# Moving one more edge tile per superstep off GpSimd, with shorter per-superstep work on VectorE and ScalarE

**Profile.** One profiled execution on the slowest core, in us unless ns is written; L12 is line 12 of the kernel. 1 busy time (PEld: TensorE's weight loads), 2 busy tenths in 40 slices (PEclk: granted clock), 3 DMA queues, 4 the chain that ended last, 5 costly groups with the idle time before them and its releaser, 6 DMA issues.

```text
span 2001.2 us, 54157 instructions
## 1 busy us (share of the span) xinstructions
PE 1329.2 (66%) x7933; PEld 1190.6 (59%) x7933; DVE 1361.0 (68%) x6581; ACT 1032.3 (52%) x7302; POOL 1427.9 (71%) x1529
## 2 busy tenths in 40 slices
PE   2377877667666676676666767666667577566676
PEld 1375666556565665665556656566566566565565
DVE  6874267767667676676676766766767667677674
ACT  5643245645545556455455564554555545545553
POOL 7777777777777777777677677777776777767761
PEclk7698889888887888887978977878778878897888
DMA  9635643443433434433334344343343433433431
GB/s 340 227 106 161 181 123 111 122 124 111 121 117 106 118 105 115 120 107 115 109 109 121 102 119 118 106 116 115 108 117 101 122 114 108 119 106 114 118 102 41
DMA packets 115792, 245.84 MB, mean 123 GB/s; under 512 B 30673, under 2 KB 65202, under 8 KB 115456
## 3 DMA queue, kind: packets, MB, share of 16 engines
q0 software_dynamic: 72320, 197.53, 34.2%
q1 hardware_dynamic: 41876, 39.05, 6.2%
q10 hardware_dynamic: 1260, 6.40, 0.8%
HBM read 230.05 MB, written 12.81 MB: 121 GB/s over the span
## 4 chain that ended last, share of the span: by engine, by line
DVE 39%; issue 31%; DVEq 9%; PE 8%; ACT 8%; DMA 2%; ACTq 2%; SPq 1%
DVE early L1248 15%; DVE M L1141 7%; DVEq L1267 5%; ACT early L935 5%; PE p_sum L709 4%; DVE here L1130 4%; DVE acc L1234 3%; DVE typ_comp L1117 2%; DVEq L1243 2%; DVE acc L1311 2%; PE p_out L656 2%; ACTq L930 1%; ACT y_nt L835 1%; DVE bn_g L1074 1%; DMA early<-h_table 1%
## 5 line engine op out<-in xcount | busy, mean ns | idle before, releaser
L587 POOL DMA_INDIRECT gath<-h_table,src_now x1441 | 1362.2, 945 | 511.0 <-issue 423.6
L709 PE MATMUL p_sum<-M,gath 128*128 128x128 f32 x6400 | 976.3, 323 | 342.7 <-DVE M L1141 236.7
L709 PEld LDWEIGHTS p_sum<-M,gath 128*128 128x128 f32 x6400 | 936.0, 235 | 389.3 <-DVE M L1141 266.3
L935 ACT COPY early<-hT 128x2 f32 x6720 | 666.2, 190 | 446.1 <-issue 437.4
L1248 DVE TENSOR_TENSOR early<-hT,p_wide 128x2 f32<-128x2 f32 x4032 | 482.1, 158 | 155.7 <-issue 155.7
L1141 DVE TENSOR_TENSOR M<-here,p_wide 128x192 f32<-128x192 f32 x1076 | 309.0, 349 | 9.3
L1234 DVE TENSOR_TENSOR acc<-acc,p_sum 128x256 f32 x269 | 111.9, 416 | 176.4 <-PE p_sum L709 175.3
L656 PE MATMUL p_out<-basis_sb,acc 128*128 128x256 f32 (+1 forms) x784 | 180.4, 384 | 19.6 <-DVE acc L1234 19.3
L1130 DVE TENSOR_TENSOR here<-dloc,p_wide 128x192 f32<-128x192 f32 x269 | 94.1, 350 | 145.8 <-issue 145.7
L656 PEld LDWEIGHTS p_out<-basis_sb,acc 128*128 128x128 f32 (+1 forms) x784 | 148.4, 191 | 46.9 <-issue 26.0
L829 ACT ACTIVATE rstd_nt<-mv_nt,eps_sb 128x1 f32<-128x1 f32 (+1 forms) x49 | 14.4, 295 | 285.0 <-DVE mv_nt L1050 279.6
(11 more groups left out here) (112 smaller groups left out, 658.5 us busy)
## 6 DMA issues: line engine op xcount, KB each, us to landing
gath<-h_table SPq DMA_DIRECT2D x2688, 1.0 KB
gath<-h_table,src_now POOLq DMA_INDIRECT x1441
hT<-in_x SPq DMA_DIRECT2D x8, 768.0 KB, 10.3
h_table<-hT ACTq DMA_DIRECT2D x8, 768.0 KB, 7.4
x_nt<-in_x SPq DMA_DIRECT2D x48, 128.0 KB, 2.2
h_nt<-h_table SPq DMA_DIRECT2D x48, 128.0 KB, 3.2
early<-h_table SPq DMA_DIRECT2D x48, 128.0 KB, 3.6
out<-y_nt SPq DMA_DIRECT2D x48, 128.0 KB, 2.0
```

What stands on the lines that cost most here:

```text
L587: pool.indirect_dma_start(to, None, table, bass.IndirectOffsetOnAxis(ap=index, axis=0)).then_inc(semaphore, 16)
L709: last = nc.tensor.matmul(p_sum[j % MS][:, half * P:(half + 1) * P], rows_at(s, j)[:, t, half * P:(half + 1) * P], M[:, j % MS, t, :, :].r ...
L935: done = nc.scalar.copy(gT[i][:, :, e:e + 1], hT[:, :, bass.ds(at[k], 1)])
```

**Starting point.**

| | before |
|---|---|
| median of 3 runs | 2004.69 us (2004.55 to 2009.66) |
| profiled execution | 2003.46 us, span 2001.2 us |
| busy share of PE, PEld, DVE, ACT, POOL | 66%, 59%, 68%, 52%, 71% |
| granted TensorE clock, mean | 0.832 |
| indirect fetches of h rows on POOL (L587) | 1441, 1362.2 us busy, 945 ns each |
| column copies on ACT (L935) | 6720, 666.2 us busy |
| column copies on DVE (L1248) | 4032, 482.1 us busy |
| clearing of the end of `acc` on DVE (L1311) | 24, one per superstep, first start 129.2 us, last start 1958.7 us |
| chain that ended last, by engine | DVE 39%, issue 31%, DVEq 9%, PE 8%, ACT 8%, DMA 2%, ACTq 2%, SPq 1% |

**Reference program.**

```python
W = jnp.einsum('rb,bio->rio', comp, basis)
h_all = jnp.einsum('ni,rio->nro', node_feats, W)          # node_feats is h
msgs = h_all[src, edge_types]
agg = jax.ops.segment_sum(msgs, dst, num_segments=node_feats.shape[0])
rgcn_out = agg + node_feats @ loop_w + h_bias
h = jax.nn.gelu(rgcn_out + node_feats, approximate=False)
...
return (h - mu) * jax.lax.rsqrt(var + LN_EPS) * ln_gamma + ln_beta
...
x = x + _L0_gnn_ref(h, src, dst, edge_type_8, ...)
```

**Modification.** In the loop, five tiles instead of four are copied by columns: VectorE does two of them (8 chunks instead of 6), ScalarE three (12 instead of 10), and GpSimd fetches 60 tiles instead of 61. The address registers of three copies are made ahead of those three copies. `M` of a group is one operation instead of four, and so is `typ_comp`. The loads of the eleven window offsets are no longer checked against bounds one by one. ScalarE clears the end of `acc` in VectorE's place. ScalarE's square root and its scaling for the node tiles stand apart, with chunks between them; VectorE's and TensorE's steps for the second node tile come one group earlier, and VectorE's last step one group later than its norm. SyncE loads the next superstep's node rows right behind each store. The loops on SyncE, GpSimd, TensorE, ScalarE and VectorE get a hint for their back edge. The diff, cut to its core:

```diff
@@ -57,21 +57,28 @@
     AW = 2 * STEP + 2 * WIN
     SETTLED = 4
     SETTLED_LAST = 1
-    APART = 3
+    APART = 2
     assert SETTLED_LAST == 1 and LAST_G > 3
     COL0 = 3
     BUILD = COL0 - 1
     SP_TILE = (8, GT - 1)
-    COL_TILES = ((6, GT - 1), (7, GT - 1), (10, GT - 2), (10, GT - 1))
+    COL_TILES = ((5, GT - 2), (5, GT - 1), (8, GT - 2), (9, GT - 1), (10, GT - 1))
     OFF_POOL = (SP_TILE,) + COL_TILES
     ROW_B = 4 * D
     LOADS = 32
     CHUNKS = P // LOADS
 
 
-    DVE_CHUNKS = [(0, c) for c in range(CHUNKS)] + [(2, 0), (2, 1)]
-    ACT_CHUNKS = [(1, c) for c in range(CHUNKS)] + [(2, 2), (2, 3)] + [(3, c) for c in range(CHUNKS)]
+    DVE_TILES, ACT_TILES = (0, 3), (1, 2, 4)
+    DVE_CHUNKS = [(i, c) for i in DVE_TILES for c in range(CHUNKS)]
+    ACT_CHUNKS = [(i, c) for i in ACT_TILES for c in range(CHUNKS)]
+    TURNS = ((4, (0, 1)), (7, (2,)), (8, (3,)), (10, (4,)))
+    NEV = len(TURNS)
+    NCT = len(COL_TILES)
+    FUSE = 3
     NDC, NAC = len(DVE_CHUNKS), len(ACT_CHUNKS)
+    assert sorted(i for _, tiles in TURNS for i in tiles) == list(range(NCT))
+    OFF = 16
     STAGES = 5
     GS = 9
     BACK = 6
@@ -483,13 +490,10 @@
 
             def list_columns(s):
 
-                sp.dma_start(col_dve[0:1, 0:P], edges(s, COL_TILES[0], 0, P)).then_inc(s_colsd, 16)
-                sp.dma_start(col_dve[0:1, P:P + 2 * LOADS], edges(s, COL_TILES[2], 0, 2 * LOADS)).then_inc(s_colsd, 16)
-                sp.dma_start(col_act[0:1, 0:P], edges(s, COL_TILES[1], 0, P)).then_inc(s_colsa, 16)
-                sp.dma_start(col_act[0:1, P:P + 2 * LOADS],
-                             edges(s, COL_TILES[2], 2 * LOADS, 2 * LOADS)).then_inc(s_colsa, 16)
-                sp.dma_start(col_act[0:1, P + 2 * LOADS:2 * P + 2 * LOADS],
-                             edges(s, COL_TILES[3], 0, P)).then_inc(s_colsa, 16)
+                for n, i in enumerate(DVE_TILES):
+                    sp.dma_start(col_dve[0:1, n * P:(n + 1) * P], edges(s, COL_TILES[i], 0, P)).then_inc(s_colsd, 16)
+                for n, i in enumerate(ACT_TILES):
+                    sp.dma_start(col_act[0:1, n * P:(n + 1) * P], edges(s, COL_TILES[i], 0, P)).then_inc(s_colsa, 16)
 
             def fetch_rows(s):
 
@@ -514,31 +518,30 @@
                 sp.dma_start(stage_h[k % STAGES][0:rows, :], h_table[k * P:k * P + rows, :]).then_inc(s_hld[k % STAGES], 16)
 
             with sp.If(windows):
+                for q, rows in PAIR:
+                    sp_load_nt(sp, q, q * P, rows)
                 sp_load_nt(sp, REST, NPAIR * STEP, REST_N)
                 sp.wait_ge(s_rtab, 16)
+
+                def store_and_load(s):
+
+                    for q, rows in PAIR:
+                        sp_store_nt(sp, q, s - 1, s * STEP - STEP + q * P, rows)
+                        sp_load_nt(sp, q, s * STEP + q * P, rows)
+
                 for s in range(1, COL0):
-                    for q, rows in PAIR:
-                        sp_load_nt(sp, q, s * STEP - STEP + q * P, rows)
                     for k in range(BLOCKS):
                         if s == (BUILD - 1 if k < STAGES else BUILD):
                             load_block(k)
-                    for q, rows in PAIR:
-                        sp_store_nt(sp, q, s - 1, s * STEP - STEP + q * P, rows)
-                    for q, rows in PAIR:
-                        sp.wait_ge(s_out[q], s * 16)
-                with sp.Fori(COL0, S_LAST) as s:
+                    store_and_load(s)
+                with nc.Fori(COL0, S_LAST, engines=[mybir.EngineType.SP], hint_back_edge=True) as s:
                     list_columns(s)
                     list_rows(s)
-                    for q, rows in PAIR:
-                        sp_load_nt(sp, q, s * STEP - STEP + q * P, rows)
                     hold(sp, s_agg, s * SG - SG + (SP_TILE[0] + 1))
                     fetch_rows(s)
-                    for q, rows in PAIR:
-                        sp_store_nt(sp, q, s - 1, s * STEP - STEP + q * P, rows)
-                    for q, rows in PAIR:
-                        hold(sp, s_out[q], s * 16)
-
-                sp_node_tiles(sp, S_LAST - 1, (S_LAST - 1) * STEP, PAIR)
+                    store_and_load(s)
+                for q, rows in PAIR:
+                    sp_store_nt(sp, q, S_LAST - 1, (S_LAST - 1) * STEP + q * P, rows)
                 sp_store_nt(sp, REST, 0, NPAIR * STEP, REST_N)
             with sp.Else():
                 sp.wait_ge(g_zeroed, 1)
@@ -733,18 +733,17 @@
 
             def turn_before(s, j):
 
-                if j == COL_TILES[0][0] - 1:
-                    hold(pe, s_cold, (s - COL0) * NDC + CHUNKS)
-                    turn_columns(0, 0)
-                if j == COL_TILES[1][0] - 1:
-                    hold(pe, s_cola, (s - COL0) * NAC + CHUNKS)
-                    hold(pe, s_ev, (s - COL0) * 3 + 1)
-                    turn_columns(1, 0)
-                if j == COL_TILES[2][0] - 1:
-                    hold(pe, s_cold, (s - COL0) * NDC + NDC)
-                    hold(pe, s_cola, (s - COL0) * NAC + NAC)
-                    turn_columns(2, 0)
-                    turn_columns(3, 1)
+                for n, (at, tiles) in enumerate(TURNS):
+                    if j == at:
+                        for i in tiles:
+                            if i in DVE_TILES:
+                                hold(pe, s_cold, (s - COL0) * NDC + CHUNKS * (DVE_TILES.index(i) + 1))
+                            else:
+                                hold(pe, s_cola, (s - COL0) * NAC + CHUNKS * (ACT_TILES.index(i) + 1))
+                        if n:
+                            hold(pe, s_ev, (s - COL0) * NEV + n)
+                        for place, i in enumerate(tiles):
+                            turn_columns(i, place)
 
             def superstep(s, groups):
                 first = isinstance(s, int) and s == 0
@@ -911,6 +914,10 @@
                 nc.scalar.copy(acc[:, :, 0:STEP], acc[:, :, STEP:2 * STEP]).then_inc(s_shift, 1)
                 act.wait_ge(s_shift, s * 3 + 4)
                 nc.scalar.copy(acc[:, :, STEP:AW - STEP], acc[:, :, 2 * STEP:AW]).then_inc(s_shift, 1)
+                act.wait_ge(s_shift, s * 3 + 5)
+                nc.scalar.activation(acc[:, :, AW - STEP:AW],
+                                     ones[:, 0:1].unsqueeze(2).to_broadcast([P, KB, STEP]),
+                                     ACT.Copy, scale=0.0).then_inc(s_shift, 1)
 
             def keep_blocks():
 
@@ -924,13 +931,16 @@
             def copy_columns(s, first, last):
 
                 if first == 0:
-                    hold(act, s_colsa, (s - COL0) * 48 + 48)
+                    hold(act, s_colsa, (s - COL0) * (16 * len(ACT_TILES)) + 16 * len(ACT_TILES))
                 for n in range(first, last):
                     i, c = ACT_CHUNKS[n]
                     _, at = nc.values_load_multi_w_load_instructions(
                         col_act[0:1, n * LOADS:(n + 1) * LOADS], engines=[mybir.EngineType.Activation], min_val=0,
                         max_val=N - 1, skip_runtime_bounds_check_because="the copy that uses it checks its own bounds")
                     for k in range(LOADS):
+                        if k % FUSE == 0:
+                            for a in at[k:k + FUSE]:
+                                act.lower_ap(hT[:, :, bass.ds(a, 1)])
                         e = c * LOADS + k
                         done = nc.scalar.copy(gT[i][:, :, e:e + 1], hT[:, :, bass.ds(at[k], 1)])
                     done.then_inc(s_cola, 1)
@@ -964,10 +975,15 @@
                 copy_columns(s, 2, 8)
                 stage_half(s, 0, GT, after)
                 act_gelu(act, 0, s - 1, P)
-                act_affine(act, 0, s - 1, P)
-                copy_columns(s, 8, NAC)
+                copy_columns(s, 8, 9)
+                act_std(act, 0, s - 1, P)
+                copy_columns(s, 9, 10)
+                act_affine(act, 0, s - 1, P, True)
                 act_gelu(act, 1, s - 1, P)
-                act_affine(act, 1, s - 1, P)
+                copy_columns(s, 10, 11)
+                act_std(act, 1, s - 1, P)
+                copy_columns(s, 11, NAC)
+                act_affine(act, 1, s - 1, P, True)
                 if after > GT:
                     stage_half(s, GT, SG, after)
                 shift(s)
@@ -1113,10 +1131,10 @@
                                         w_rel.unsqueeze(1).to_broadcast([P, ST, NR]),
                                         ALU.is_equal).then_inc(s_coef, 1)
                 dve.wait_ge(s_coef, s * 3 + 1)
-                for b in range(NB):
-                    last = nc.vector.tensor_tensor(typ_comp[:, 0:ST, b, :], typ_is[:, 0:ST, :],
-                                                   w_comp[:, b:b + 1, :].to_broadcast([P, ST, NR]), ALU.mult)
-                last.then_inc(s_coef, 1)
+                nc.vector.tensor_tensor(typ_comp[:, 0:ST, :, :],
+                                        typ_is[:, 0:ST, :].unsqueeze(2).to_broadcast([P, ST, NB, NR]),
```

(69 more changed lines are left out.)

**Forecast.** The prediction took ScalarE as tightest engine at 75 to 78 us, above GpSimd's 75 us floor; a likeliest step of 76.7 us, 2.8 us less, saved 59 us over 21 loop steps: 1945 us, range 1905 to 2000 us.

**Effect.** Run time went up by 3.4%.

| | before | after |
|---|---|---|
| median | 2005.2 us (2004.55 to 2009.66, 4 runs) | 2073.58 us (2070.2 to 2077.86, 4 runs) |
| ratio to before | | 1.0337, 95% interval 1.0313 to 1.0362 |
| span of the profiled execution | 2001.2 us | 2076.0 us |
| granted TensorE clock, mean | 0.832 | 0.803 |

The clearing of `acc`, once per superstep and now on ACT, started first at 122.9 us and last at 2032.9 us: a superstep takes (2032.9 - 122.9) / 23 = 83.0 us, where it took 79.5 us.

The account below looks back on a forecast made before the run.

Parts of the forecast that it names:

- near 75 us: VectorE's step time after the change: two chunks add nearly 10 us, some 8.5 us given back, part of a wait gone.
- the longest of three such sums: Superstep set by the tightest of GpSimd, VectorE and ScalarE: likeliest 76.7 us, 2.8 us less than before.
- VectorE's 4.99 us wait for TensorE's sums: VectorE's wait for TensorE, said to come of ScalarE's late chunks; part of the 4.99 us can go.
- The way named for the other side: ScalarE's unshortened chunks between square root and scaling hold up VectorE: step 80.5 us, 2026 us; chance of slower 0.13.
- The floor of GpSimd: GpSimd's fetches per superstep: 60 x 1.25 = 75 us, about 4.5 us below the step before the change.
- the 1910 us: Whole kernel time, about 1910 us, if chunks shrink by a quarter and GpSimd's floor of 75 us holds.
- the quarter that it asked for: Column-copy chunks: shrinking by a quarter was the condition for a step at GpSimd's 75 us and about 1910 us.
- the tightest engine: ScalarE per step: two chunks and a clearing add nearly 12 us, making it tightest at 75 to 78 us.
- M was sized rightly too: VectorE's M in eleven groups: perhaps 0.2 us saved of each 1.15 us, 2 us in all.
- the start of a step: VectorE's checked loads and loop edge as a step begins: perhaps 3 us of 6.67 us saved.

**Why the prediction was wrong.**

**The cause.** The changed kernel is slower because it turns (transposes on TensorE) each tile that VectorE copies right behind the last of its copies. TensorE takes its instructions in order, so the turn stops the groups behind it until VectorE has finished its pass, and then VectorE waits for the turn and for the group that could not start. Over the whole run TensorE's idle time before turns, waiting for VectorE's copies, rose from 27.4 to 451.0 us. With both turns, and the groups that use their tiles, put one later and nothing else altered, that wait was 18.8 us and the kernel took 1903.55 us instead of 2073.58. So the two places cost 170 us, 8.1 us in each of the 21 loop steps, and the rest of the change saves 99.9 us against the 2003.49 us of the kernel before, timed beside it.

The Trainium skill, page "PSUM — Partial Sum Buffer", section "Engine vs sequencer instructions", says that TensorE's matmuls start and complete in program order. The timeline of the kernel after agrees: between the end of group 3 and the turn at 1053.87 us no group ran, for 11.12 us.

**The step that failed: summing each engine by itself.** The prediction added up VectorE's work after the change and found "near 75 us", and took the step as the longest of three such sums, 76.7 us. Such a sum holds only while the engines run ahead of each other as far as before. The new table of turns took that lead away: in the old kernel at least one group lay between a VectorE tile's last chunk and its turn, in the new one none. The prediction has no term for TensorE and does not speak of the places of the turns: its sums count tiles and chunks, and for no turn does it say what its last input is and which engine's pass makes it. TensorE already waited a little at VectorE's old turn, in the kernel before:

```profile
1031.27 0.41 PE L731 MATMUL p_out<-ident,early 128*128 128x128 f32 x2 [1.48 <-DVE early L1248]
```

This 1.48 us could have told that no group of lead was to spare. Putting only that turn of the old kernel one group earlier took it from 2003.49 to 2115.37 us.

**A wait read too simply.** The prediction put VectorE's 4.99 us wait for TensorE's sums near the end of a step down to ScalarE's late chunks, and hoped for a part of it. On TensorE the group that it waited for ran without a pause right behind the second node tile's products; ScalarE's chunks, over which the chain of that stretch does run, held only the turn behind that group:

```profile
1050.56 1.01 PE L647 MATMUL p_out<-bias_sb,ones 1*128 1x256 f32 x2
1051.50 1.13 PE L649 MATMUL p_out<-loop_sb,hT_nt 128*128 128x256 f32 x4
1052.47 3.62 PE L656 MATMUL p_out<-basis_sb,acc 128*128 128x256 f32 x16
1055.92 2.84 PE L709 MATMUL p_sum<-M,gath 128*128 128x128 f32 x24
1059.65 0.63 PE L731 MATMUL p_out<-ident,early 128*128 128x128 f32 x4 [0.89 <-ACT early L935]
```

After the change a wait of that kind is still there (4.94 us, at 1026.35 us), now behind a turn for which ScalarE's chunks came 4.04 us late. It is not what made the kernel slower: with both of VectorE's turns later TensorE still waited 87.8 us in all for ScalarE's copies, against 110.2 us.

**The way named for the other side was another one.** It was that ScalarE's twelve chunks would not get shorter and that those between square root and scaling would hold up VectorE. ScalarE's chunks did get shorter, from 3.12 + 1.84 to about 3.12 + 1.0 us, and VectorE waited before its reciprocal, for ScalarE's square root, 0.36 us as before. Spreading the second node tile's steps out again and taking ScalarE's chunks out from between them made the changed kernel slower, 2111.31 us. In the kernel with both turns later VectorE did wait there, 73.9 us in 40 times (between 344 and 1850 us), and that kernel was the fastest.

**What was right.** The floor of GpSimd (POOL in the profile): 60 fetches of 1.25 us are 75 us, and with the turns later the step is 75.5 us. There POOL pauses nowhere, and 1903.55 us lies near the 1910 us that the prediction gave for a step at that floor, though the chunks shrank by less than the quarter that it asked for. The prediction also expected ScalarE to become the tightest engine, at 75 to 78 us; in the kernel with both turns later the chain that ended last lies 40% on ScalarE and 7% on POOL, and ScalarE's shift of `acc` starts every 75.2 us in the loop, so its path is as long as POOL's floor. M was sized rightly too, 0.2 us less per group. Under-sized was the start of a step: 6.67 us of idle time became 1.38 us, where I had counted 3 us saved. VectorE's chunk fell by a fifth in the rows shown, from 4.81 to 3.78 us, and by 15% over all chunks with the idle time before them (637.8 us for 126 chunks, 724.1 us for 168). The register work shows what changed: in the kernel before, each copy had a register instruction of its own; after the change there are 1848 for 5376 copies, one ahead of up to three copies. First before, then after:

```profile
L1248 DVEq FUSED_REGOPS  x4032: 46/46/46, 284.4 to 1929.0; - x192
L1248 DVE TENSOR_TENSOR early<-hT,p_wide x4032: 157/158/161, 284.5 to 1929.1; 128x2 f32<-128x2 f32 x192
```

```profile
L1268 DVEq FUSED_REGOPS  x1848: 76/93/117, 282.0 to 2007.6; - x185
L1270 DVE TENSOR_TENSOR early<-hT,p_wide x5376: 150/153/163, 282.1 to 2007.8; 128x2 f32<-128x2 f32 x200
```

After the change the copies take 153 ns instead of 158 ns each, but follow one another every 2.54 / 32 = 79 ns instead of 3.81 / 32 = 119 ns. This gain is real and was hidden by the turns.

**What stays open.** How the 99.9 us saved divide among the other parts (60 fetches, shorter chunks, the shorter start of a step, loads of node rows behind stores) was not tried apart, nor whether POOL's fetches or ScalarE's path limit the kernel with both turns later. How much of the 170 us is waiting and how much the slower clock behind the waits (last section) was not tried apart either.

**What to carry to other kernels.**

When work moves between engines, write down for every hand-over the last instruction that feeds it and the place in the consumer's in-order stream where it is taken; leave some of the consumer's work between the two (here one group was enough: TensorE's wait fell from 451.0 to 18.8 us). A per-engine sum of durations is a floor, and here it was reached only with that lead: two places in a table were worth 170 us. A slower result after shortening the pieces is a sign to look at who waits for whom before blaming the pieces.

**What the runs showed that was not expected.**

At these turns the group that ran behind TensorE's stop was slowed as well. Granted clock and busy time of PE around the first turn in the kernel after (columns: stretch in us, its length, busy time and instructions, granted clock, DMA share, GB/s):

```profile
1031.40:1034.70 3.30, 3.29 (x30) 1.00 0.33 108
1042.80:1053.80 11.00, 0.00 (x0) 0.62 0.38 108
1053.80:1056.60 2.80, 2.73 (x13) 0.50 0.40 113
1056.60:1059.60 3.00, 3.00 (x18) 0.60 0.36 111
1059.60:1064.60 5.00, 5.00 (x23) 1.00 0.36 110
```

TensorE did nothing for 11 us, came back at 0.50 of its clock, which is 1.2 GHz, and was at full clock, 2.4 GHz, after 1059.6 us. The 24 matmuls of group 4, on which VectorE waits there, took 4.88 us; 24 matmuls at full clock (at 1031.85 us) took 2.84 us. So about 2 us of the loss at this turn is the slower clock. With both turns later, the group behind the same turn ran at full clock:

```profile
1055.90:1059.40 3.50, 3.38 (x28) 1.00 0.41 115
```

The Trainium skill, page "TensorE: Matmul & The Clock Gate", section "Part 1: The HAM clock gate", calls the slow clock the default state that activity releases. The rows above agree, from 0.50 after the idle stretch to 1.00.

Over the whole run the slower clock does not explain the loss: a matmul of the groups took 310 ns on average in the kernel after, 319 ns with both turns later and 323 ns in the kernel before. At these turns it counted because VectorE stood waiting for just that group (2.72 us for group 4).

Also not expected: one early turn cost the old kernel 5.3 us a step, more than the 3.6 us (75.8 / 21) that the first early turn cost in the changed kernel.
